# Earlier loads of the first queries and keys, logits on four column groups, and heads copied out in two halves

### What does this kernel compute?

```python
q = (x @ Wq).reshape(Bx, Tx, H, d).transpose(0, 2, 1, 3)     # H = 16 heads of d = 16
w = jax.nn.softmax(quadrant_weights)
k_eff1 = w[0] * k1 + w[1] * k2
k_eff2 = w[2] * k1 + w[3] * k2
attn = (einsum('bhqc,bhkc->bhqk', q1, k_eff1) + einsum('bhqc,bhkc->bhqk', q2, k_eff2)) * scale
out = einsum('bhqk,bhkd->bhqd', jax.nn.softmax(attn, axis=-1), v)
...
logits = jnp.einsum('sbd,de->sbe', x, Wg) + bg + bias        # 16 experts
vals, idx = jax.lax.top_k(logits, 2)
```

### What was edited?

The 24 loads of the first two units move from before the store of chunk 6 to behind the stores of chunks 2 to 5, six loads each. The logits of a chunk are made by four column groups of 32 columns (16 used, the rest zeros), 128 rows each, and turned back by one matmul. The copy of the heads is split into two of 256 columns; each follows an exponential of the step right after the last of a sum (blocks 0 and 2), and `pv_done` and `ot_kept` count halves.

```diff
-                def load_qk(sp, u, r):
+                QK_LOADS = 4 * len(PAIR_Q)
+
+                def load_qk(sp, u, r, some=range(QK_LOADS)):
...
-                            def body(c, h):
-                                if isinstance(c, int) and c == NC - 2:
-
-                                    for h2 in range(2):
-                                        sp.wait_ge(stored[h2], 16 * (NC // 2))
-                                    for u in range(2):
-                                        load_qk(sp, u, u)
+                            FIRST_STORED = SEQ // CW
+                            for c in range(NC):
+                                h = c % 2
                                 sp.wait_ge(lo_ready, 2 * DK * (c + 2))
-                                sp.sem_inc(parts_turn, 1)
                                 sp.dma_start(pqk[:, :, :, :, ds(CW * c, CW)].rearrange("s a k p n -> p (s a k) n"),
                                              parts[:, h].rearrange("p s a k n -> p (s a k) n").bitcast(F32)).then_inc(stored[h], 16)
-                            chunks(sp, body)
+                                u, second = divmod(c - FIRST_STORED, 2)
+                                if 0 <= u < 2:
+                                    for h2 in range(2):
+                                        sp.wait_ge(stored[h2], 16 * 2)
+                                    load_qk(sp, u, u, range(second * QK_LOADS // 2, (second + 1) * QK_LOADS // 2))
...
-            wg = sbuf(s0, "wg", [P, DK, E])
+            wg = sbuf(s0, "wg", [P, DK, LANES])
...
-            lT = [t[0:E].rearrange("e t x -> e (t x)")[:, 0:CW] for t in (C, tmp)]
+            b1r = hot1[0:E * EK].rearrange("p t x -> p (t x)")[:, 0:P]
+            lT = [t[:].rearrange("p t x -> p (t x)")[:, 0:P] for t in (C, tmp)]
+            lanes_of = ident[:].rearrange("p (k e) -> p k e", e=LANES)[:, :, 0:E]
...
-                    sp.dma_start(wg[:], wg_in.rearrange("(k p) e -> p k e", p=P)).then_inc(small, 16)
+                    sp.wait_ge(wg_zeroed, 1)
+                    sp.dma_start(wg[:, :, 0:E], wg_in.rearrange("(k p) e -> p k e", p=P)).then_inc(small, 16)
...
+                    nc.gpsimd.memset(wg[:], 0.0).then_inc(wg_zeroed, 1)
...
-                        nc.scalar.copy(lT[h], ps[0:E, 5 + h, 0:CW]).then_inc(lt_kept, 1)
+                        nc.scalar.copy(lT[h], ps[:, 5 + h, 0:P]).then_inc(lt_kept, 1)
...
-                            last = nc.tensor.matmul(ps[0:E, 5 + h, 0:CW], wg[:, dk], xT[:, h, dk], start=(dk == 0), stop=(dk == DK - 1))
+                            for k in range(CT):
+                                last = nc.tensor.matmul(ps[LANES * k:LANES * (k + 1), 5 + h, 0:P], wg[:, dk], xT[:, h, dk, k * P:(k + 1) * P],
+                                                        start=(dk == 0), stop=(dk == DK - 1))
...
-                        for k in range(CT):
-                            last = nc.tensor.matmul(ps[:, 4, ds(E * (CT * c + k), E)], lT[h][:, k * P:(k + 1) * P], ident[0:E, 0:E],
-                                                    start=True, stop=True, skip_group_check=True)
-                        last.then_inc(lg_done, 1)
+                        nc.tensor.matmul(ps[:, 4, ds(CT * E * c, CT * E)], lT[h], lanes_of, start=True, stop=True, skip_group_check=True).then_inc(lg_done, 1)
...
-            def keep_heads(u, qc):
-
-                act.wait_ge(pv_done, STEPS * u + KT * (qc + 1))
+            def keep_heads(u, qc, part):
+
+                act.wait_ge(pv_done, WPARTS * (STEPS * u + KT * (qc + 1) - 1) + part + 1)
                 if u > 0:
                     act.wait_ge(heads_moved, 16 * MOVES * u)
-                nc.scalar.copy(OT[:, qc * BANK:(qc + 1) * BANK], ps[:, OT_BANK]).then_inc(ot_kept, 1)
+                nc.scalar.copy(OT[:, qc * BANK + part * PART:qc * BANK + (part + 1) * PART],
+                               ps[:, OT_BANK, part * PART:(part + 1) * PART]).then_inc(ot_kept, 1)
...
-                    if kt == 1 and h == 0:
-                        if step > KT:
-                            keep_heads(u, 0)
+                    if kt == 0 and h % 2 == 0:
+                        if step > 0:
+                            keep_heads(u, 0, h // 2)
                         elif u > 0:
-                            keep_heads(u - 1, 1)
+                            keep_heads(u - 1, 1, h // 2)
...
-                    if kt == 0 and STEPS * u + step > 0:
-                        pe.wait_ge(ot_kept, 2 * u + step // KT)
+                kept_before = WPARTS * (QC * u + step // KT)
+                if kt == 0 and part == 0 and kept_before > 0:
+                    pe.wait_ge(ot_kept, kept_before)
+                if kt == KT - 1 and part > 0:
+                    pe.wait_ge(ot_kept, kept_before + part)
...
-                if part == WPARTS - 1:
-                    last.then_inc(pv_done, 1)
+                last.then_inc(pv_done, 1)
```

More of the change, by code:

```diff
@@ L202, in transformer_kernel @@
                 kq_loaded = [sem(f"kq_loaded{r}") for r in range(RING)]
-                def load_qk(sp, u, r):
+                QK_LOADS = 4 * len(PAIR_Q)
+                def load_qk(sp, u, r, some=range(QK_LOADS)):
                     b, g = u // UPB, u % UPB
                     src = pqk.rearrange("s a k p t -> s a (k p) t").rearrange("s a (g h c) t -> s a g c h t", h=HG, c=HD)
[L208 to L213, removed]
+                    for n in some:
+                        side, j, y = 1 - n // (2 * len(PAIR_Q)), n // 2 % len(PAIR_Q), n % 2
+                        part = (PAIR_K, PAIR_Q)[side][j]
+                        row = HALF * y + HD * j
+                        sp.dma_start(KQ[r][row:row + HD, side].bitcast(F32),
+                                     src[1 - side, part, ds(g, 1), :, HR * y:HR * (y + 1), ds(SEQ * b, SEQ)].rearrange("g c h t -> (g c) h t")).then_inc(kq_loaded[r], 16)
                 with ExitStack() as s1:
@@ L234, in transformer_kernel @@
                     qk_done, hi_ready, lo_ready = (sem(n) for n in ("qk_done", "hi_ready", "lo_ready"))
-                    v_done, v_kept, parts_turn = sem("v_done"), sem("v_kept"), sem("parts_turn")
+                    v_done, v_kept = sem("v_done"), sem("v_kept")
                     ones_set = sem("ones_set")
@@ L1338, in moe @@
             xT = sbuf(s0, "e_xT", [P, 2, DK, CW])
-            wg = sbuf(s0, "wg", [P, DK, E])
+            LANES = P // CT
+            wg = sbuf(s0, "wg", [P, DK, LANES])
             bgb = sbuf(s0, "bgb", [P, 2, E])
-            b1r = sbuf(s0, "b1r", [E * EK, P])
             L, hot1, hot2, tmp, C = (sbuf(s0, "r_" + n, [P, NT, E]) for n in ("logits", "hot1", "hot2", "tmp", "sums"))
-            assert CW <= NT * E
-            lT = [t[0:E].rearrange("e t x -> e (t x)")[:, 0:CW] for t in (C, tmp)]
+            assert P <= NT * E and E <= LANES
+            b1r = hot1[0:E * EK].rearrange("p t x -> p (t x)")[:, 0:P]
+            lT = [t[:].rearrange("p t x -> p (t x)")[:, 0:P] for t in (C, tmp)]
+            lanes_of = ident[:].rearrange("p (k e) -> p k e", e=LANES)[:, :, 0:E]
             top, at = (sbuf(s0, "r_" + n, [P, 2, NT]) for n in ("top", "at"))
@@ L1371, in moe @@
                 sem("r_" + n) for n in ("small_loaded", "x_tr", "xT_ready", "logits_done", "b1_tr", "b1_kept", "steps", "exp", "consts", "counted", "iotas"))
-            lt_done, lt_kept = sem("r_lt_done"), sem("r_lt_kept")
+            lt_done, lt_kept, wg_zeroed = sem("r_lt_done"), sem("r_lt_kept"), sem("r_wg_zeroed")
             hot_ready, gap_ready, one_hot, with_part, with_tile, summed = (sem("r_" + n) for n in ("hot_ready", "gap_ready", "one_hot", "with_part", "with_tile", "summed"))
@@ L1382, in _ @@
                 def _(sp):
-                    sp.dma_start(wg[:], wg_in.rearrange("(k p) e -> p k e", p=P)).then_inc(small, 16)
+                    sp.wait_ge(wg_zeroed, 1)
+                    sp.dma_start(wg[:, :, 0:E], wg_in.rearrange("(k p) e -> p k e", p=P)).then_inc(small, 16)
                     sp.dma_start(bgb[:, 0], bg_in.partition_broadcast(P)).then_inc(small, 16)
                     sp.dma_start(bgb[:, 1], bias_in.partition_broadcast(P)).then_inc(small, 16)
-                    sp.dma_start(b1r[:], b1_in.rearrange("e (k p) -> (e k) p", p=P)).then_inc(small, 16)
+                    sp.dma_start(b1r, b1_in.rearrange("e (k p) -> (e k) p", p=P)).then_inc(small, 16)
                     for h in range(2):
@@ L1561, in _ @@
                     pe.wait_ge(small, 64)
-                    nc.tensor.transpose(ps[:, 7, 0:E * EK], b1r[:], ident[0:E * EK, 0:E * EK]).then_inc(b1_tr, 1)
+                    nc.tensor.transpose(ps[:, 7, 0:E * EK], b1r, ident[0:E * EK, 0:E * EK]).then_inc(b1_tr, 1)
                     pe.sem_inc(x_tr, 1)
@@ L1899, in _ @@
                     if h == 0 and STEPS * u + step >= 2:
-                        act.wait_ge(pv_done, STEPS * u + step - 1)
+                        act.wait_ge(pv_done, WPARTS * (STEPS * u + step - 1))
```

(15 more changed lines are left out.)

### Where does the old version spend its time?

One profiled execution on the slowest core, in us unless ns is written; L12 is line 12 of the kernel. 1 busy time (PEld: TensorE's weight loads), 2 busy tenths in 40 slices (PEclk: granted clock), 3 DMA queues, 4 the chain that ended last, 5 costly groups with the idle time before them and its releaser, 6 DMA issues. The chain is left out here.

```text
span 1848.3 us, 39878 instructions
## 1 busy us (share of the span) xinstructions
PE 1569.6 (85%) x13929; PEld 1028.1 (56%) x13930; DVE 1215.2 (66%) x2121; ACT 991.2 (54%) x2005; POOL 432.0 (23%) x569
## 2 busy tenths in 40 slices
PE   5949999999999999998789976889787299999990
PEld 4824333333333333334678865878674189888880
DVE  6639999999999999911478867666656822222225
ACT  2410888888888888883154422333223145554442
POOL 2119000000000000000112126222212355555550
PEclk9965999999999999997899986999897599999995
DMA  5682133333333443000100001332209432222118
GB/s 180 221 193 36 27 55 57 42 54 42 55 51 53 67 58 58 9 20 16 15 1 1 1 13 48 94 93 77 65 2 310 145 105 66 67 65 65 62 63 275
DMA packets 117613, 135.14 MB, mean 73 GB/s; under 512 B 27028, under 2 KB 91560, under 8 KB 117352
## 3 DMA queue, kind: packets, MB, share of 16 engines
q1 hardware_dynamic: 104712, 107.60, 25.1%
q0 software_dynamic: 7584, 20.72, 3.5%
q10 hardware_dynamic: 5184, 4.98, 0.8%
HBM read 92.23 MB, written 36.04 MB: 69 GB/s over the span
## 5 line engine op out<-in xcount | busy, mean ns | idle before, releaser
L1862 DVE TENSOR_REDUCE mx<-ps 128x1 f32<-128x1024 f32 x512 | 616.7, 1220 | 39.6 <-PE ps L1984 37.8
L1901 ACT ACTIVATE PR<-ps 128x512 f32<-128x512 f32 x1024 | 559.9, 595 | 140.3 <-PE ps L2026 74.3
L1984 PE MATMUL ps<-KQ 48*128 48x512 f32 x1024 | 393.3, 468 | 30.6 <-PEq L238 24.2
L2026 PE MATMUL ps<-KQ 50*128 50x512 f32 x1024 | 374.6, 445 | 0.0
L2010 PE MATMUL ps<-PR,VO 128*32 128x256 f32 x4096 | 328.2, 392 | 31.9 <-ACT OT L1891 31.5
L2026 PEld LDWEIGHTS ps<-KQ 50*128 50x128 f32 x1024 | 153.1, 186 | 211.0 <-ACT PR L1901 204.5
L2010 PEld LDWEIGHTS ps<-PR,VO 128*32 128x32 f32 x4096 | 81.7, 108 | 219.9 <-ACT PR L1901 121.1
L1984 PEld LDWEIGHTS ps<-KQ 48*128 48x128 f32 x1024 | 160.2, 196 | 60.8 <-DVE mx L1862 35.0
L1742 PE MATMUL ps<-eW,e_hiddenT 128*128 x632 | 155.4, 389 | 5.1 <-DVE e_hiddenT L1719 2.6
L1752 PEld LDWEIGHTS ps<-e_xinT,e_w 128*128 128x128 f32 x1264 | 154.9, 193 | 5.7 <-issue 1.7
L1752 PE MATMUL ps<-e_xinT,e_w 128*128 128x128 f32 x1264 | 155.5, 277 | 1.1 <-ACT e_xinT L1684 1.1
(11 more groups left out here) (276 smaller groups left out, 2160.0 us busy)
## 6 DMA issues: line engine op xcount, KB each, us to landing
KQ<-qk_parts SPq DMA_DIRECT2D x192, 128.0 KB, 6.0
qk_parts<-parts SPq DMA_DIRECT2D x8, 2048.0 KB, 6.9
TB<-toeplitz_lines SPq DMA_DIRECT2D x32, 512.0 KB, 5.5
eW<-in_L_ffn_W SPq DMA_DIRECT2D x16, 512.0 KB, 7.1
eW<-in_L_ffn_W SPq DMA_DIRECT2D x8, 1024.0 KB, 12.2
e_got<-expert_outputs SPq DMA_DIRECT2D x16, 512.0 KB, 10.2
X<-in_L_attn_x SPq DMA_DIRECT2D x8, 512.0 KB, 4.4
V<-OT SPq DMA_DIRECT2D x64, 64.0 KB, 6.5
```

Source lines behind the costliest of these rows:

```text
L1862: nc.vector.tensor_reduce(mx[:, u % RING, h * QT + q:h * QT + q + 1], ps[:, b:b + 2].rearrange("p a n -> p (a n)"), AX, ALU.max, negate=Tr ...
L1901: nc.scalar.activation(PR[:, kt % 2, h], ps[:, st_bank(u, s)], ACT.Exp).then_inc(exp_done, 1)
L1984: made = nc.tensor.matmul(ps[:, max_bank(u, t) + k], kq[half(h, KROWS), 1, h % HR, q * P:(q + 1) * P], kq[half(h, KROWS), 0, h % HR, k * B ...
L2026: nc.tensor.matmul(ps[:, st_bank(u, s)], kq[half(h, AROWS), 0, h % HR, kt * P:(kt + 1) * P], kq[half(h, AROWS), 1, h % HR, qc * BANK:(qc + ...
```

### How long did it take before?

| | |
|---|---|
| median of 3 runs | 1851.45 us |
| profiled execution, its own time | 1850.05 us |
| its span | 1848.3 us |
| TensorE busy | 1569.6 us, 85% |
| VectorE busy | 1215.2 us, 66% |
| ScalarE busy | 991.2 us, 54% |
| row maxima, VectorE, 512 reductions | 1220 ns each |
| exponentials, ScalarE, 1024 of 128x512 | 595 ns each |
| 8 matmul records of the heads' products of one half step | 0.64 us; the next half step's begin 1.23 us later |
| copy of 128 columns of PSUM by ScalarE, elsewhere in the kernel | 0.27 us |
| transfers, 42 to 51 us (one chunk of queries and keys) | share 0.62, 233 GB/s |
| transfers, 98 to 104 us (loads of the first two units) | share 1.06, 131 GB/s |
| routing, a chunk's logits on TensorE | begin 3.83 us apart |
| routing, a chunk's normalisation on VectorE | begins 3.6 to 3.7 us apart |

### What was expected?

The prediction took TensorE to bound attention (half step 1.23 us, VectorE's reduction 1.22 us) and VectorE to pace the changed routing. Gains of 20 + 13 + 9 = 42 us gave 1810 us, 8 in 10 between 1795 and 1828.

### Faster or slower?

The edit saved 2.6% of the run time.

The changed kernel takes 1804.24 us (median of 4 runs, 1801.26 to 1808.79) against 1853.6 us (4 runs, 1850.39 to 1857.02): ratio 0.9744, 95% interval 0.9719 to 0.977, so 49 us less.

The account below looks back on a forecast made before the run.

Parts of the forecast that it names:

- sum of 42 us: Whole kernel: gains of 20 us at attention's bank changes, 13 us at its start and 9 us in the routing.
- the second term: Start of attention: loads moved under earlier chunks let attention begin sooner, a gain of 13 us.
- the third: Routing: logits on four column groups leave VectorE setting the pace, a gain of 9 us.
- Bank change: Attention's head sums: half copies a step earlier leave about 0.4 us of wait per change; 31 x 0.65 = 20 us gained.
- the forecast's worry about ScalarE's fullness: Attention: two copies of about 0.37 us each push back the step's last exponential, keeping about 0.4 us of wait per change.
- Start of attention: Of 24.2 us TensorE idles there, 13 us gained, by loads issued earlier and last stores at about 109 us.
- the forecast's rest of 9 us: Before attention: load time beyond the 14 of about 23 us that four chunks absorb, pushing the last stores to about 109 us.
- Routing: Logits on four column groups, turned by one matmul: VectorE sets the pace at 3.6 us a chunk, 9 us gained.
- The tail behind the last normalisation: Routing: about 3.5 us left between the last normalised rows and the logits.
- The way to the other side: Attention: ScalarE, held twice per bank change, loses 2.2 us instead of 1.1, costing 34 us; 1863 us in all.

### Why was the prediction right in its time, and where its steps missed?

The forecast was 1810 us, in a range from 1795 to 1828, as a sum of 42 us; the kernel took 1804.24 us against 1853.6 us before, ratio 0.9744 (0.9719 to 0.977). Two causes of like size carry this, with a third behind them. The sums of the heads use one bank of PSUM in turn, and the next sum may begin only when ScalarE has copied the last one out. That copy now stands ahead of exponentials that it used to follow, which takes 0.66 us from each of 31 such changes of bank (20.5 us in the trace; with this part alone the kernel took 1832.9 us against 1853.5). The loads of the first queries and keys now run under the chunks that TensorE works on, so attention begins at 103 us and not at 122 us (with this part alone 1832.0 us). The logits of the experts on four column groups give 7 us in the trace. The profiled executions are 44.1 us apart: 20.5 + 19.2 + 7.0 us for the three parts, 3.1 us in stretches that the change doesn't touch, less 4.7 us for the clock, 0.5 us for a new wait at the end of attention and 0.5 us that stay open. That the sum of 42 us came so near is in part luck, as the second term was 6 us too small and the third 2 us too large, and the clock was not in it.

**Bank change, forecast 20 us: the size was right, the mechanism only in part.** A turn is the heads' products of one half step (the beat of TensorE in attention, 1.23 us). The forecast said that the half copies come a step earlier and that TensorE's part runs on meanwhile, with about 0.4 us of wait left per change. Left are 0.43 us (1.66 us from turn to turn), against 1.09 us before. The half copies do lie beside TensorE's scores (one starts at 209.08 us, the next turn at 209.61 us), though never beside a turn that writes the same bank: in the last step of a sum the second turn waits for the first half's copy. But splitting the copy was not what gained the time. With one whole copy of 512 columns, only moved from behind the next step's first exponential to ahead of it, the change of bank took 1.58 us and the kernel 1826.6 us. Before, the finished sum was ready about 0.9 us ahead of the copy (the turn ends at 204.28 us, the copy starts at 205.23 us), and ScalarE finished one exponential and did another in between. The Trainium skill ("TensorE: Matmul & The Clock Gate", the section on the array as 16 blocks of 32x32) says that ScalarE takes its instructions in strict order; the trace agrees, as the copy starts behind the exponential written ahead of it in each of the two orders. Two half copies take 0.37 + 0.39 us on ScalarE, one whole copy 0.59 us, and the forecast's worry about ScalarE's fullness is what is left: after the change TensorE waits 32 times, 8.8 us in all, for the step's last exponential. What the halves would gain at the old place of the copy, no run shows.

**Start of attention, forecast 13 us: the direction was right, the term too small.** Before, the loads of the first queries and keys stood in the queue ahead of the last two stores of the stage that makes them in 8 chunks, and attention waited for those stores. The trace shows 19.2 us, of which 1.0 us lies ahead of the wait, as the chunks end at 97.0 and not at 98.0 us (0.6 us of it at the kernel's first matmul, which the loads don't touch). With the loads in their old place, three other profiles began attention 0.6 to 2.5 us earlier than this one, so the part's worth is 16.7 to 19.2 us. The step that missed was that the loads would take about 23 us of transfer time, of which 14 us fit into the free time of four chunks, and that the rest would push the last stores to 109 us. It left out the free time of the chunk behind these four, some 3.4 us by its own figure, and it added rates as if the two kinds of transfer took turns. From 51 to 92 us loads and stores together moved 311 GB/s, 12.8 MB. The 3.1 MB of loads at 131 GB/s and the 9.6 MB of stores at 409 GB/s (both by themselves, in the trace of before) would have needed 24 + 23.5 = 47.5 us. So 6.5 us vanished in the overlap. With the 3.4 us that makes 9.9 us, an estimate that covers the forecast's rest of 9 us: the transfers were no longer full between 92 and 95.6 us (share 0.65), the backlog was gone when the last store was issued at 95.6 us, and the stage ends with that store alone. That the loads' own time had to be hidden, and that their order behind the stores was not enough, was shown by issuing them behind the last store: attention then began at 116.6 us, after 19.0 us of waiting for them, and the kernel took 1843.7 us against 1853.5.

**Routing, forecast 9 us: mis-sized, 7 us.** That VectorE's normalisation would set the pace of the chunks held (3.6 to 3.7 us a chunk, and TensorE waits 9.9 us in seven pieces for its normalised rows). The tail behind the last normalisation was put at 3.5 us and measured 5.5 us. Part of it is the clock: with the short logits TensorE idled some 1.6 us a chunk, its granted clock fell from 1.00 to 0.50 (from 2.4 to 1.2 GHz) at about 1375 us, and the eight matmuls that turn the last chunk's rows took 1.91 us where those of the five chunks before it took 1.09. With the long logits TensorE was busy without a gap and the granted clock stayed at 1.00 there. The kernel with this part alone shows the same fall (0.50 from 1414 to 1416 us), and the same 7 us. By itself it took 1845.0 us against 1852.8, and its ratio, 0.9971 (0.9941 to 1.0001), doesn't exclude no gain; the trace does. The Trainium skill ("TensorE: Matmul & The Clock Gate", Part 3 on packing small matmuls) says that outputs on separate groups of 32 partitions run at the same time; the trace agrees, with 16 matmuls of 128 columns in 0.64 us in place of 4 of 512 columns in 1.89 us.

**What the forecast left out: the clock at the start of attention.** At half clock a half step takes 2.16 us and not 1.23. Half steps with all their work began 19 us earlier than before, but the clock rose only 16 us after that, and 5 us after it in the profile before. That cost 6.9 us against 2.3 us and hides 4.7 us of the gain in this pair of profiles. Why it rose when it did isn't settled: over seven profiles of seven kernels (before, after and five variants) the delay was 5 to 31 us, in no order that goes with the edits.

**The way to the other side** (ScalarE held twice per change of bank, 2.2 us lost at each, 1863 us) did not come about: ScalarE did wait for the sums, 33 times and 8.9 us in all, but only 0.43 us were lost per change.

### What carries over to other kernels?

Where an engine works in order and is nearly full, look at what it does between the moment when a blocking piece of work is ready and the moment when it begins: moving a whole copy ahead of one exponential gave all that two half copies gave. Transfers whose data are ready early belong under earlier work, and not merely out of the way of later ones: what they cost by themselves then disappears (17 to 19 us for the loads), while issuing them behind the last store gained only 3 to 6 us. An interval of 0.3% to either side of the ratio doesn't resolve a gain of 7 us in this kernel; a stretch between two fixed instructions in the trace does.

### What did the runs show of the hardware that was not expected?

- Loads to 16 partitions at 131 GB/s and stores from 128 partitions at 409 GB/s, each with the transfer share over 1, took 41 us side by side for what these rates, added up, put at 47.5 us.
- TensorE's clock stayed at half for 5 to 31 us of unbroken work once attention ran full half steps. The kernel with the halves alone ran 14 of them at 2.16 us and one in part, that with the loads alone four and one in part. The cost was 13.4 and 4.2 us, so two profiles should be compared with these half steps counted.
- With TensorE's part of the routing shorter its clock fell: 0.50 from about 1375 to 1378 us, where it was 1.00 with the longer work, although no idle time between its bursts there was over 1.7 us. Turning the last chunk's rows then took 0.8 us more.
